# VectorE's node turns cut in two and interleaved, and one wait fewer between two stores

### Which function is being tuned?

```python
h = jnp.maximum(_layernorm(x, axis=-1), 0.0)
x = x + _L0_gnn_ref(h, src, dst, edge_weight, L0_gnn_weight, L0_gnn_bias)   # sum of weighted rows
...
x = x + _L1_gnn_ref(h, edge_index, L1_gnn_W1, ...)   # three attention layers (GAT), elu between
...
x = x + _L2_gnn_ref(h, edge_attr_128, ...)           # gated mean over the edges, then batch norm
...
x = x + _L3_gnn_ref(h, edge_weight, src, dst, ...)   # max over messages, then two products
```

### Which lines change?

Two things are changed. In `unload_sums` SyncE no longer waits for the first store of a pair before it issues the second. In `update_nodes` VectorE's turn is cut at the point where its statistics (or h, in the mode `elu`) are done: `take_in` holds what comes before, `hand_out` the addition of the bias to the product and the copy to `own`. The order becomes `take_in` of turn t+1, then `hand_out` of turn t. The instructions are the same, and the orders of GpSimd, SyncE, ScalarE and TensorE are untouched.

```diff
@@ unload_sums
                 for i in range(2):
                     sp.wait_ge(copied[i], it + 1 + UP)
-                    if i == 1:
-                        sp.wait_ge(stored[0], it * 16 + 16 + UP)
                     sp.dma_start(sums[bass.ds((it + i * (steps - half)) * 4 * P, 4 * P), :].rearrange("(j p) f -> p j f", p=P),
@@ update_nodes, VectorE
-            with dve.Fori(0, NG // 2) as turn:
-                for i in range(2):
-                    it = turn * 2 + i
-                    x, s, ex, own = xs[i], ss[i], exs[i], owns[i]
...
+            def take_in(turn, i):
+                it = turn * 2 + i
+                x, s, ex = xs[i], ss[i], exs[i]
...
+            def hand_out(turn, i):
+                it, own = turn * 2 + i, owns[i]
+                for j in range(len(tables)):
+                    sig.wait_before(dve, f"table{j}_stored", it, 16)
+                for r, blocks in enumerate(rounds):
+                    sig.wait(dve, f"product{r}_made", it)
...
+                if placed is not None:
+                    sig.wait(dve, "out_made", it)
+                    sig.raise_(nc.vector.tensor_copy(own[:, :, :], out[:, :, F - own_width:F]), "own_copied")
+                    sig.wait(dve, "own_copied", it)
+            take_in(0, 0)
+            with dve.Fori(0, NG // 2 - 1) as turn:
+                take_in(turn, 1)
+                hand_out(turn, 0)
+                take_in(turn + 1, 0)
+                hand_out(turn, 1)
+            take_in(NG // 2 - 1, 1)
+            hand_out(NG // 2 - 1, 0)
+            hand_out(NG // 2 - 1, 1)
```

More of the change, by code:

```diff
@@ new lines, in take_in @@
+            def take_in(turn, i):
+                it = turn * 2 + i
+                x, s, ex = xs[i], ss[i], exs[i]
+                if has_sums:
+                    dve.wait_ge(gathered[i], turn * per_slot + (g0[i] + per_turn))
+                if has_x:
+                    sig.wait(dve, f"x_loaded{i}", turn, 16)
+                if loop:
+                    H = loop
+                    sums_w, sums_m = s[:, :, KL:KL + H], s[:, :, KL + H:KL + 2 * H]
+                    sig.wait(dve, f"extra_loaded{i}", turn, 16)
+                    sig.raise_(nc.vector.tensor_tensor(el[:, :, :], ex[:, :, KL:KL + H], ex[:, :, KL + H:KL + 2 * H], ALU.add), "l0")
+                    sig.raise_(nc.vector.tensor_scalar(m0[:, :, :], sums_w, 0.5, -BIG, ALU.is_lt, ALU.mult), "l1")
+                    sig.wait(dve, "l0", it)
+                    sig.raise_(nc.vector.scalar_tensor_tensor(el[:, :, :], el[:, :, :], 0.2, el[:, :, :], ALU.mult, ALU.max), "l2")
+                    sig.wait(dve, "l1", it)
+                    sig.raise_(nc.vector.tensor_tensor(m0[:, :, :], m0[:, :, :], sums_m, ALU.add), "l3")
+                    sig.wait(dve, "l2", it)
+                    sig.wait(dve, "l3", it)
+                    sig.raise_(nc.vector.tensor_tensor(mx[:, :, :], m0[:, :, :], el[:, :, :], ALU.max), "l4")
+                    sig.wait(dve, "l4", it)
+                    nc.vector.tensor_tensor(ab[:, 0, :, :], m0[:, :, :], mx[:, :, :], ALU.subtract)
+                    sig.raise_(nc.vector.tensor_tensor(ab[:, 1, :, :], el[:, :, :], mx[:, :, :], ALU.subtract), "l5")
+                    sig.wait(dve, "ab_exp", it)
+                    sig.raise_(nc.vector.tensor_tensor(den[:, :, :], sums_w, ab[:, 0, :, :], ALU.mult), "l6")
+                    sig.wait(dve, "l6", it)
+                    sig.raise_(nc.vector.scalar_tensor_tensor(den[:, :, :], den[:, :, :], 1e-16, ab[:, 1, :, :], ALU.add, ALU.add), "l7")
+                    sig.wait(dve, "l7", it)
+                    sig.raise_(nc.vector.reciprocal(den[:, :, :], den[:, :, :]), "l8")
+                    sig.wait(dve, "l8", it)
+                    for j in range(2):
+                        last = nc.vector.tensor_tensor(ab[:, j, :, :], ab[:, j, :, :], den[:, :, :], ALU.mult)
+                    sig.raise_(last, "l9")
+                    sig.wait(dve, "l9", it)
+                    for j, of in enumerate((s, ex)):
+                        by_head = of[:, :, 0:KL].rearrange("p n (h c) -> p n h c", h=H)
+                        last = nc.vector.tensor_tensor(by_head, by_head, ab[:, j, :, :].rearrange(
+                            "p n (h o) -> p n h o", o=1).to_broadcast([P, GROUP, H, KL // H]), ALU.mult)
+                    sig.raise_(last, "l10")
+                    sig.wait(dve, "l10", it)
@@ L1076, in _ @@
                     if mode == "elu":
                         sig.wait_before(dve, "h_turned", it)
[L1078 to L1088, removed]
-                        for j in range(GROUP):
-                            last = nc.vector.bn_stats(stats[:, j, :], x[:, j, :])
-                        sig.raise_(last, "n0")
-                        sig.wait(dve, "n0", it)
-                        dve.sem_inc(k.held, 1)
-                        for j in range(GROUP):
-                            last = nc.vector.bn_aggr(mv[:, j, :], stats[:, j, :])
-                        sig.raise_(last, "stats_made")
-                        sig.wait(dve, "dev_made", it)
-                        sig.raise_(nc.vector.reciprocal(rstd[:, :], dev[:, :]), "n1")
-                        sig.wait(dve, "n1", it)
-                        sig.raise_(nc.vector.scalar_tensor_tensor(shift[:, :], mv[:, :, 0], -1.0, rstd[:, :], ALU.mult, ALU.mult), "scale_made")
@@ L1102, in _ @@
-                    for j in range(len(tables)):
-                        sig.wait_before(dve, f"table{j}_stored", it, 16)
-                    for r, blocks in enumerate(rounds):
-                        sig.wait(dve, f"product{r}_made", it)
-                        for b, a in enumerate(range(blocks[0], blocks[-1] + 1, BANK)):
-                            n = min(BANK, blocks[-1] + 1 - a)
-                            last = nc.vector.tensor_tensor(out[:, a:a + n, :], ps_o[:, b, 0:n * F].rearrange("p (n f) -> p n f", n=n),
-                                                           over_blocks(b_out[:, :], n), ALU.add)
-                        sig.raise_(last, "out_made" if r == len(rounds) - 1 else "bank_read")
@@ L1111, in _ @@
-                    if placed is not None:
-                        sig.wait(dve, "out_made", it)
-                        sig.raise_(nc.vector.tensor_copy(own[:, :, :], out[:, :, F - own_width:F]), "own_copied")
-                        sig.wait(dve, "own_copied", it)
+                    sig.raise_(nc.vector.tensor_tensor(s[:, :, 0:KL], s[:, :, 0:KL], ex[:, :, 0:KL], ALU.add), "sums_finished")
+                    sig.wait(dve, "sums_finished", it)
+                if lift is not None:
+                    sig.wait(dve, "lift_made", it)
+                    for bank, (a, n) in enumerate(((0, 4), (4, GROUP - 4))):
+                        last = nc.vector.tensor_tensor(s[:, a:a + n, :], ps_l[:, bank, 0:n * D].rearrange("p (n f) -> p n f", n=n),
+                                                       over_blocks(b_in[:, :], n), ALU.add)
+                    sig.raise_(last, "u0")
+                    sig.wait(dve, "u0", it)
+                    sig.raise_(nc.vector.tensor_tensor(x[:, :, :], x[:, :, :], s[:, :, :], ALU.add), "x_made")
+                    sig.wait(dve, "x_made", it)
@@ new lines, in take_in @@
+                if mode == "residual" and lift is None:
+                    sig.raise_(nc.vector.tensor_tensor(s[:, :, :], s[:, :, :], over_blocks(b_in[:, :]), ALU.add), "u0")
+                    sig.wait(dve, "u0", it)
+                    sig.raise_(nc.vector.tensor_tensor(x[:, :, :], x[:, :, :], s[:, :, :], ALU.add), "x_made")
+                    sig.wait(dve, "x_made", it)
+                if mode == "norm":
+                    sig.wait(dve, f"extra_loaded{i}", turn, 16)
+                    sig.raise_(nc.vector.tensor_scalar(count[:, :], cnt[:, bass.ds(it * GROUP, GROUP)], 1.0, None, ALU.max), "u0")
+                    sig.wait(dve, "u0", it)
+                    sig.raise_(nc.vector.reciprocal(count[:, :], count[:, :]), "u1")
+                    sig.wait(dve, "u1", it)
+                    sig.raise_(nc.vector.tensor_tensor(s[:, :, :], s[:, :, :], per_block(count[:, :], D), ALU.mult), "u2")
+                    sig.wait(dve, "u2", it)
+                    sig.raise_(nc.vector.tensor_tensor(s[:, :, :], s[:, :, :], ex[:, :, :], ALU.add), "u3")
+                    sig.wait(dve, "u3", it)
+                    sig.raise_(nc.vector.tensor_tensor(s[:, :, :], s[:, :, :], over_blocks(bn[:, 4, :]), ALU.mult), "u4")
+                    sig.wait(dve, "u4", it)
+                    sig.raise_(nc.vector.tensor_tensor(s[:, :, :], s[:, :, :], over_blocks(bn[:, 5, :]), ALU.add), "u5")
+                    sig.wait(dve, "u5", it)
+                    sig.raise_(nc.vector.scalar_tensor_tensor(x[:, :, :], s[:, :, :], 0.0, x[:, :, :], ALU.max, ALU.add), "x_made")
+                    sig.wait(dve, "x_made", it)
@@ new lines, in take_in @@
+                if mode == "elu":
+                    sig.wait_before(dve, "h_turned", it)
```

(33 more changed lines are left out.)

### What did one profiled run look like?

One profiled execution on the slowest core, in us unless ns is written; L12 is line 12 of the kernel. 1 busy time (PEld: TensorE's weight loads), 2 busy tenths in 40 slices (PEclk: granted clock), 3 DMA queues, 4 the chain that ended last, 5 costly groups with the idle time before them and its releaser, 6 DMA issues. The chain is left out here.

```text
span 21205.8 us, 230512 instructions
## 1 busy us (share of the span) xinstructions
PE 11090.0 (52%) x47533; PEld 8108.7 (38%) x47533; DVE 11215.5 (53%) x42294; ACT 2673.7 (13%) x6003; POOL 13940.3 (66%) x14343
## 2 busy tenths in 40 slices
PE   6666677665355543555435554355553333344444
PEld 5444454443244432444324443244433333223333
DVE  5888868887344434555445554455544444433333
ACT  0000000000111111111111111111112111111111
POOL 0777717776377766777567775677754777457775
PEclk9999999999777766777667776677765666655555
DMA  1333330000222233222222222222223333344454
GB/s 43 104 106 107 106 26 5 4 4 10 81 79 79 79 85 77 73 74 72 67 70 72 74 74 67 63 67 68 68 70 93 105 105 105 108 132 153 154 154 131
DMA packets 1996737, 1702.85 MB, mean 80 GB/s; under 512 B 788401, under 2 KB 1718575, under 8 KB 1980216
## 3 DMA queue, kind: packets, MB, share of 16 engines
q0 software_dynamic: 454464, 740.12, 13.8%
q1 hardware_dynamic: 1083822, 728.17, 11.7%
q10 hardware_dynamic: 458095, 231.36, 3.9%
HBM read 1223.74 MB, written 481.39 MB: 80 GB/s over the span
## 5 line engine op out<-in xcount | busy, mean ns | idle before, releaser
L1626 POOL DMA_INDIRECT p_rows<-gat_table,p_meta x4992 | 5101.5, 1022 | 1616.3 <-issue 1520.4
L723 POOL DMA_INDIRECT p_rows<-table_l,p_meta x3328 | 3157.3, 949 | 1505.6 <-issue 1059.3
L676 PE MATMUL p_ps_sum<-p_hot,p_rows 128*128 128x256 f32 (+1 forms) x6656 | 1553.9, 400 | 2162.5 <-DVE p_rows L761 1335.7
L1740 DVE TENSOR_TENSOR acc<-p_ps_sum,acc 102x256 f32 (+1 forms) x2496 | 1046.2, 419 | 2710.6 <-PE p_ps_sum L1864 2670.7
L1864 PE MATMUL p_ps_sum<-p_hot,p_rows 128*102 128x256 f32 (+3 forms) x9984 | 2404.8, 394 | 15.9 <-DVE p_hot L1719 15.7
L676 PEld LDWEIGHTS p_ps_sum<-p_hot,p_rows 128*128 128x128 f32 x6656 | 1357.6, 242 | 2390.8 <-issue 2206.4
L459 POOL DMA_INDIRECT ordered_dst<-p_moved,p_place x1664 | 1594.8, 958 | 948.7 <-issue 525.1
L434 PE MATMUL p_ps_read<-p_table,p_low_t 128*128 128x98 f32 x6656 | 1884.3, 444 | 434.4 <-DVE p_picked L380 434.4
L1864 PEld LDWEIGHTS p_ps_sum<-p_hot,p_rows 128*102 128x102 f32 (+1 forms) x9984 | 1841.9, 208 | 488.6 <-issue 49.3
L459 POOL DMA_INDIRECT ordered_src<-p_moved,p_place x1664 | 1594.9, 958 | 553.1 <-issue 506.3
L1962 POOL DMA_INDIRECT p_rows<-table_l,p_meta x1664 | 1570.5, 944 | 567.6 <-issue 545.3
(11 more groups left out here) (318 smaller groups left out, 18008.1 us busy)
## 6 DMA issues: line engine op xcount, KB each, us to landing
p_attr<-ordered_src SPq DMA_DIRECT2D x208, 512.0 KB, 4.5
gated_kept<-p_gated ACTq DMA_DIRECT2D x208, 512.0 KB, 2.8
p_factor<-gated_kept SPq DMA_DIRECT2D x208, 512.0 KB
p_factor<-edge_row SPq DMA_DIRECT2D x104, 1024.0 KB
best_rows<-p_back ACTq DMA_DIRECT2D x104, 1024.0 KB
p_moved<-in_edge_attr SPq DMA_DIRECT2D x207, 512.0 KB
p_rows<-table_l,p_meta POOLq DMA_INDIRECT x4992
p_rows<-gat_table,p_meta POOLq DMA_INDIRECT x4992
```

Of the source, the lines that this page charges most:

```text
L676: last = self.nc.tensor.matmul(self.ps[pair % n][0:self.width, 0:P + j * P], row_of_tile(2 * pair + j), self.hot[h][:, pair, j * P:P + j * ...
L723: pool.indirect_dma_start(out=rows[h][:, t, :], out_offset=None, in_=table, in_offset=bass.IndirectOffsetOnAxis(ap=index[:, t:t + 1], axis ...
L1626: pool.indirect_dma_start(out=rows[j][:, t, :], out_offset=None, in_=table, in_offset=bass.IndirectOffsetOnAxis(ap=of[:, a, u:u + 1], axis ...
L1740: nc.vector.tensor_tensor(to, ps_sum[pair % SLOTS][0:W, :], to, ALU.add).then_inc(s["added"], 1)
```

### How long did it take before?

| what | us |
|---|---|
| median of three runs | 21196.65 (21195.38 to 21198.83) |
| profiled execution | 21207.49, span 21205.8 |
| VectorE busy | 11215.5 (53% of the span) |
| GpSimd busy | 13940.3 (66%) |
| TensorE busy | 11090.0 (52%) |
| gathers of the node stages on GpSimd, line 954, 490 issues | 472.7 |
| scatters of the node stages on GpSimd, line 964, 294 issues | 315.1 |
| VectorE idle before line 576 (copy in `unload_sums`), ended by a store's landing, 65 times | 125.0 |
| a load of 512 KB that SyncE issues, issue to landing (median of 208) | 4.5 |

### What was predicted before the run?

GpSimd was taken to set the pace in the three scatter stages, with a new dependence in its chain. Terms of +380, -100 and about 0 us gave about +285 us, so 21,480 us, in 21,380 to 21,590.

### Did it help?

Slower: a run takes 1.2% more time than it did.

The changed kernel takes 21435.74 us, the median of four runs (21432.94 to 21473.33); the kernel before measured beside it takes 21197.74 us. The ratio is 1.0116 with a 95% interval of 1.0103 to 1.013: the change costs 238 us. The profiled execution is the longest of the four (span 21471.6 us), so the spans differ by 266 us; what exceeds 238 us lies in phases whose instructions are the same in both kernels.

The account below looks back on a forecast made before the run.

Parts of the forecast that it names:

- The ring: Three stages with a scatter: GpSimd's scatter of turn t must await VectorE's first half of turn t+1; +380 us in the sum.
- an elu turn: Two elu stages with a scatter: GpSimd idles 12.7 us where 1.0 us stood, 12 times 11.7 us each, +281 us.
- the residual stage: Other stage with a scatter: VectorE's first half takes 5.3 us, so 12 times 8.2 us, +98 us.
- faster issue beside an idle VectorE: Way to a faster kernel: GpSimd regains most lost time, scatter-free stages keep 400 us; about 21,050 us, faster given 0.05.
- The gain elsewhere: Three stages without a scatter: some 460 us of product waits in 42 turns, partly returning as load waits; about -100 us.
- VectorE comes to wait for SyncE's load of the next turn: Scatter-free stages: load of turn t+2, issued behind the store of turn t, brings back 6 to 11 us as a wait.
- The first stage: Stage without a scatter or batch norm: a gain of 4 us a turn.
- the lift stage: Stage with the lift, no scatter: a gain of 4 us a turn.
- The batch norm stage: Stage with batch norm, no scatter: no gain.
- The unloading: Unloading of sums: two stores already overlap across pairs and each buffer still waits for its own store; about 0.

### Why was the prediction right in direction and in most of its sum?

The forecast was 21,480 us, in 21,380 to 21,590; measured were 21,435.74. The main cause of the slowdown is a ring of waits between GpSimd and VectorE in the three node stages with a scatter. GpSimd scatters turn t before it gathers turn t+2, the changed VectorE hands out turn t only after it has taken in turn t+1, so neither engine works while the other does. With VectorE's old order put back in these three stages alone the kernel took 21094.83 us, 341 us less than the changed kernel. With the changed VectorE order kept everywhere, but GpSimd's gather put ahead of its scatter, it took 21030.92 us and GpSimd's total wait for VectorE's `own` fell from 447.1 us to 8.3.

**The ring: forecast +380 us, shown 341 to 349.** The forecast held that GpSimd, after each gather, idles for the gather's landing, for the first half of VectorE's turn and for its second half up to the scatter. For an elu turn it summed these to 12.7 us; the trace has 12.6 and 12.7. For the residual stage it summed 9.2 us, and the trace has 8.9. GpSimd's idle time ahead of its scatters rose from 150.7 to 530.9 us, so by the 380 us of the forecast. That it came out to the microsecond is partly luck. The forecast took 1.0 us as the idle time that stood there before, from a turn near the end of a stage; in most turns it was 0.3. Against this, the kernel before already waited 7.5 to 8.5 us ahead of the first and the last scatter of each stage, which the forecast left aside.

The term that was left out is what the scatters give back. They became cheaper, 967 ns instead of 1072, which is 31 us over 294 of them and leaves 349 us. The changed kernel is 341 us slower than the one with the old order in these stages, and 349 us when each is set against the kernel before that was measured beside it. The prediction named faster issue beside an idle VectorE, but only as a way to a faster kernel, where it was to make up most of the lost time; it made up a twelfth of it, and the sum had nothing for it.

GpSimd did not gather around the blocked scatter: it idled 12.6 us with the next gather behind it, and it stopped idling when the program had the gather first. The Trainium skill, in "TensorE: Matmul & The Clock Gate", section "Architectural detail: the array is 16× 32×32, not 1× 128×128", describes the queues of the compute engines other than TensorE as strictly first in, first out. The traces agree, by the 12.6 us above.

**The gain elsewhere: forecast -100 us, measured -85 in the stage windows.** The step that VectorE comes to wait for SyncE's load of the next turn, issued only behind the product's store, was right. Waits of 5.0, 7.1 and 11.0 us a turn stand in the first, the lift and the batch norm stage, where the forecast had 6 to 11. The first stage gained 3.9 us a turn (13.3 to 9.4), as forecast. The term that was mis-sized is the lift stage: forecast 4 us a turn, measured 2.3 (26.7 to 24.3). Its turn waits for the second of two loads: in the turn read, that load was issued 0.6 us behind the first and VectorE went on 5.4 us after its issue began, where the first stage has one load and 4.0 us. That the second load is what lengthens the landing was not run by itself. The batch norm stage gained 2.5 us in all, where nothing was forecast. That the load was what stood in the way is shown by a run in which SyncE issues it ahead of the product's store: 200 us less than the changed kernel, of which 197 lie in these three stages (35, 28 and 134), the scatter stages unmoved to 2 us.

**The unloading: forecast 0, read as -16.5 us from the windows of five unloadings.** The forecast held that two stores already overlap across pairs and that each buffer's own store sets the pace. The copies of the changed kernel still wait for a store, but a pair takes 3.2 us instead of 3.4. The wait that SyncE no longer keeps between two stores had thus been worth about 0.25 us in each of 65 pairs. This was read from the traces and not run by itself.

The forecast's two terms, +380 and -100, add up to +280, which it wrote as about +285; the 5 us change nothing in the account.

### What carries over to other kernels?

Before two halves of an engine's loop are interleaved, write down the order of every other in-order engine and look for an item that now waits for the next turn: in the scatter stages the wait that was hidden beside GpSimd's work was worth nothing, and the new dependence in GpSimd's order was paid almost in full (349 of 380 us). An order that runs one turn ahead has to be given to all engines of the loop: the producers here (gathers, loads) had to run two turns ahead. The same edit was a loss of 238 us by itself, and with one swap on GpSimd a gain of 175 us (21206.08 to 21030.92). That swap and the earlier load, worth 200 us on the changed kernel, were not run together.

### What did the runs show of the hardware?

An indirect DMA's issue on GpSimd costs more beside some VectorE work. In the kernel with the gather first, issues beside an idle VectorE take 0.94 to 1.01 us. This scatter of its timeline takes 1.65; it runs through a multiplication and most of an addition of 672 elements, each with both inputs in SBUF:

```profile
13185.85 0.85 DVE L1039 TENSOR_TENSOR p_ex<-p_ex,p_ab 128x672 f32<-128x672 f32 x1
13185.89 1.65 POOL L965 DMA_INDIRECT placed<-p_own,p_index  x1 [0.30 <-issue]
13186.83 0.86 DVE L1045 TENSOR_TENSOR p_s<-p_s,p_ex 128x672 f32<-128x672 f32 x1
```

Two issues on, one that has a VectorE row with a single input beside it for 0.56 us took 0.96. The mean of a scatter was 1072, 1067 and 1077 ns in the three kernels in which VectorE works beside the scatters, and 967 and 964 ns in the two in which it waits. The Trainium skill, "SBUF — State Buffer", section "Who interferes with whom", says that a VectorE instruction with two SBUF inputs contends with a GpSimd instruction that reads SBUF, over a read interface that they share. The lengthened issues agree with that in direction; the VectorE rows themselves stayed at 0.85 and 0.86 us. That the shared interface is the cause was not tested.
